# A selective scan split into two halves of the tokens, inside a two-layer kernel on eight cores

**Trace summary.** How to read it: one execution, slowest core, us unless ns; L and a number is a source line. 1 busy time by engine, 2 the same in 40 slices (tenths; PEclk the granted TensorE clock), 3 DMA queues, 4 the chain that set the end, 5 groups by cost and what they waited for, 6 DMA issues and landing times.

```text
span 690.2 us, 9275 instructions; the slowest of 8 cores (684.3 to 690.2 us)
## 1 busy us (share of the span) xinstructions
PE 524.4 (76%) x3666; PEld 343.7 (50%) x3666; DVE 481.1 (70%) x820; ACT 274.1 (40%) x341; POOL 270.5 (39%) x186
## 2 busy tenths in 40 slices
PE   3999068999989899997979456646745565698998
PEld 3846045555545576664433143434534343575476
DVE  4157249588888525568686999999999999965001
ACT  1222001334343468645676443333343334154410
POOL 1000031399998001001112787677777667001100
PEclk9999569699999999999995756765588777599999
DMA  8914684000000000000000101001100100000001
GB/s 224 304 50 152 177 250 135 3 2 3 1 4 2 3 2 2 3 0 1 2 1 32 60 31 62 31 30 47 46 31 31 61 30 1 0 1 0 1 15 47
DMA packets 19682, 32.45 MB, mean 47 GB/s; under 512 B 4051, under 2 KB 12755, under 8 KB 19635
## 3 DMA queue, kind: packets, MB, share of 16 engines
q1 hardware_dynamic: 18406, 30.73, 14.5%
q10 hardware_dynamic: 1232, 1.12, 0.5%
HBM read 24.25 MB, written 1.21 MB: 37 GB/s over the span
## 4 chain that ended last, share of the span: by engine, by line
PE 42%; DVE 29%; issue 14%; DMA 5%; ACT 5%; SPq 3%; POOL 0%; DVEq 0%; POOLq 0%; ACTq 0%
DVE arena L1312 10%; DVE arena L1324 9%; PE PS L1553 5%; PE PS L1510 5%; DVE slots L1149 4%; PE PS L1797 4%; PE PS L1807 4%; PE PS L1523 3%; DMA arena<-arena 3%; SPq L511 2%; PE PS L1383 2%; PE PS L1782 2%; DMA arena<-in_WqT 2%; PE PS L1424 2%; PE PS L1657 2%
## 5 line engine op out<-in xcount | busy, mean ns | idle before, releaser
L1757 PE MATMUL PS<-ident,arena 128*128 128x128 f32 x512 | 101.8, 364 | 95.3 <-DVE arena L1324 68.7
L719 POOL TENSOR_TENSOR arena<-arena 128x1024 f32<-128x1024 f32 x64 | 151.6, 2371 | 56.3 <-DVE arena L1324 52.8
L1757 PEld LDWEIGHTS PS<-ident,arena 128*128 128x128 f32 x512 | 82.4, 189 | 127.6 <-DVE arena L1324 59.7
L1324 DVE TENSOR_TENSOR_SCAN arena<-PS,arena 128x1024 f32<-128x1024 f32 x64 | 145.1, 2272 | 0.0
L1149 DVE TENSOR_REDUCE slots<-PS 128x1 f32<-128x512 f32 (+1 forms) x192 | 98.6, 553 | 43.0 <-PE PS L1513 30.3
L918 ACT ACTIVATE PS<-arena,a_neg 128x1024 f32<-128x1024 f32 x64 | 71.5, 1117 | 87.6 <-DVE arena L1324 87.0
L893 ACT ACTIVATE arena<-PS 128x1024 f32<-128x1024 f32 x72 | 73.6, 1024 | 76.6 <-PE PS L1523 56.0
L1312 DVE SCALAR_TENSOR_TENSOR arena<-PS,c_t,arena 128x512 f32<-128x512 f32 x112 | 77.8, 728 | 2.1 <-PE PS L1757 1.7
L1510 PE MATMUL PS<-arena 96*128 96x512 bf16 (+1 forms) x192 | 62.7, 350 | 6.2 <-DVE slots L1149 2.7
L1523 PE MATMUL PS<-arena 99*128 99x128 bf16 x576 | 58.0, 224 | 2.2 <-DMA arena<-n_pieces 1.9
L1553 PE MATMUL PS<-arena 128*32 128x128 f32 x1152 | 53.7, 284 | 0.0
(11 more groups left out here) (237 smaller groups left out, 857.4 us busy)
## 6 DMA issues: line engine op xcount, KB each, us to landing
arena<-b_d SPq DMA_DIRECT2D x16, 512.0 KB, 3.6
arena<-arena SPq DMA_DIRECT2D x24, 256.0 KB
z_first<-in_x SPq DMA_DIRECT2D x2, 512.0 KB, 8.0
arena<-in_WqT SPq DMA_DIRECT2D x1, 1024.0 KB, 12.2
arena<-in_WkT SPq DMA_DIRECT2D x1, 1024.0 KB, 15.1
w_in<-in_WvT SPq DMA_DIRECT2D x1, 1024.0 KB, 17.7
X<-in_L_ffn_W_expT SPq DMA_DIRECT2D x1, 1024.0 KB, 13.7
w_con<-in_L_ffn_W_con SPq DMA_DIRECT2D x1, 1024.0 KB, 9.9
```

Of the source, the lines that this page charges most:

```text
L719: u_ready.step(pool.tensor_tensor(u_r[n % URING], dtx[:, d], bb[(s + 1) % 2], ALU.mult))
L1324: h_ready.step(V.tensor_tensor_scan(h_r[n % HRING], a_psum[n % 2], u_r[n % URING], 0.0, ALU.mult, ALU.add))
L1757: last = tr(PS[:, TURN_BANKS[n % len(TURN_BANKS)], d * P:(d + 1) * P], h_r[(s * DTL + d) % HRING][:, i * P:(i + 1) * P], ident[:, :])
```

**Timings so far.**

| what | value |
|---|---|
| time, median of 3 runs (lowest to highest) | 700.07 us (691.38 to 701.41) |
| the profiled execution: time, span of its slowest core | 691.98 us, 690.2 us |
| spans of the eight cores | 684.3 to 690.2 us |
| busy share of the span: PE, DVE, ACT, POOL | 76%, 70%, 40%, 39% |
| attention's output turned for half 1 (PE L1587) starts | 298.61 us |
| first scan instruction starts | 391.21 us |
| last scan instruction ends | 598.73 us |

**Reference program.**

```python
x = x + ga * attention(layernorm(x) ...)          # layer 0: latent attention, 16 heads
x = x + gb * pointwise_ffn(layernorm(x) ...)      # layer 0: 64 x 16 relu network
h = layernorm(x) * (1 + ca) + sa                  # layer 1: selective scan, 512 channels, 16 states
xr, z = split(h @ W_in.T)
xs = silu(causal_conv(xr, taps=4) + conv_b)
dt_r, b, c = split(xs @ W_x.T)
dt = softplus(dt_r @ W_dt.T + b_dt)
for t in tokens:                                  # h: (512, 16)
    h = exp(dt[t] * a) * h + dt[t] * xs[t] * b[t]
    y[t] = (h * c[t]).sum(states) + D * xs[t]
x = x + ga * ((y * silu(z)) @ W_out.T)
x = x + gb * butterfly_ffn(layernorm(x) ...)      # layer 1: 256 -> 1024 -> gelu -> 256
```

**Patch.** The scan becomes two scans of 512 tokens, each of 64 instructions. The final state of every channel is copied (`h_last`) and starts the second scan; the convolution keeps three columns of half 0 (`xr_last`). The whole front of half 0 is placed beside the attention, the first scan beside the front of half 1, and the second scan beside half 0's out-projection, norm and feed-forward. Two of four token tiles of each half are now summed on TensorE (before one of eight). All 16 terms of the relu network go to TensorE (before 10); the multiplication by `D`, before on VectorE, is done by matmuls with diagonal matrices; `dt_ready` and `dtx` move from VectorE to GpSimd, and the stores from ScalarE's queue to SyncE's.

```diff
-    J_PE = J - 6
-    HRING, URING, ABANKS, OUT_BANKS = 7, 4, (4, 6), (4, 5)
-    SCALED, TURN_BANKS, SUM_BANKS = (4,), (0, 1, 2), (3,)
+    TILES = S * DTL
+    HRING, URING, A_BANKS, TURN_BANKS = 2 * DTL, 4, (4, 5), (6, 7)
+    SUMMED, SUM_BANKS = (1, 3), (2, 3)
+    ADDED = [i for i in range(TH) if i not in SUMMED]
-    FRONT_STEP, RATE, LATE = LEAD + half_ends[-3] + LAG + 3, 2.20, 55
-    GIVES_WAY = ((0, 0, 1), (51, 53, 2.0), (64, 86, 2.0), (70, 96, 1.5), (84, 117, 2.5))
+    FRONT_STEP, RATE, LATE = LEAD + half_ends[-3] + LAG + 3, 3.60, 90
+    SCAN_AT, SCAN_STEP = LATE, 1.60
         def place(h, p):
-            if h:
-                return LATE + p
-            first, at, rate = [way for way in GIVES_WAY if p >= way[0]][-1]
-            return at + rate * (p - first)
+            return LATE * h + p
+        def at_scan(n):
+            return SCAN_AT + SCAN_STEP * n
+        def after_scan(h, n):
+            return at_scan((h + 1) * TILES + n)
...
@@ GpSimd
+                    dt_ready[h].step(pool.tensor_tensor(dt_t[h][d], dt_t[h][d], sp_e[h][d], ALU.add))
+                    dtx_ready[h].step(pool.tensor_tensor(dtx[h][d], dt_t[h][d], xs[h][:, d, :], ALU.mult))
+            def inputs():
+                for n in range(NH * TILES):
+                    yield at_scan(n) - 3
...
+                    u_ready.step(pool.tensor_tensor(u_r[n % URING], dtx[h][d], bb[s % 2], ALU.mult))
@@ ScalarE
+            def decays():
+                for n in range(NH * TILES):
+                    yield at_scan(n) - 2
...
+                    a_ready.step(A(whole(A_BANKS[n % 2]), dt_t[h][d], ACT.Exp, scale=a_neg[:, s:s + 1]))
+            def scaled_states():
+                for s in range(NH * S):
+                    for j, i in enumerate(SUMMED):
+                        yield at_scan((s + 1) * DTL + 1 + i)
...
@@ VectorE
-                d_read[h].step(V.tensor_tensor(y_s[:, h * TH + i], whole(DBANKS[i % 2]), d_all[:, :], ALU.mult))
+            def scans():
+                for n in range(NH * TILES):
+                    yield at_scan(n)
...
+                    first = h_last[:, at // DTL, at % DTL:at % DTL + 1] if h else 0.0
+                    h_ready.step(V.tensor_tensor_scan(state(n), whole(A_BANKS[n % 2]), u_r[n % URING], first,
+                                                      ALU.mult, ALU.add))
+            def added_states():
+                for s in range(NH * S):
+                    for j, i in enumerate(ADDED):
+                        yield at_scan((s + 1) * DTL + 1 + i) + 0.1
...
@@ TensorE
+            def turned_states():
+                for s in range(NH * S):
+                    for i in range(TH):
+                        yield at_scan((s + 1) * DTL + i) + 0.1
...
+            def summed_states():
+                for s in range(NH * S):
+                    for j, i in enumerate(SUMMED):
+                        yield at_scan((s + 1) * DTL + 2 + i) + 0.2
...
+                        y_summed.step(mm(bank, ident[:, :], scaled_t[j], start=(s % S == 0), stop=(s % S == S - 1)))
+            def tail(h):
...
+                for f in range(FT):
+                    yield after_scan(h, 16.5 + 2.4 * (f // 2))
...
+            parts = due([steps(h) for h in range(NH)] + [turned_states(), summed_states()] + [tail(h) for h in range(NH)])
```

More of the change, by code:

```diff
@@ L289, in adaln_kernel @@
[L289 to L310, removed]
+        def tiles_at(at, n):
+            return [part(at + HALF * i, HALF) for i in range(n)]
@@ new lines, in adaln_kernel @@
+        yT = [tiles_at(0, CT), tiles_at(16384, CT)]
+        xs = [part(at, DTL * HALF).rearrange("p (d t) -> p d t", d=DTL) for at in (0, 17408)]
+        temps = [[part(first + i * QU, QU) for i in range(6)] for first in (2048, 19456)]
+        s0, g0 = ([f[n] for f in temps] for n in range(2))
+        r0 = [f[2:] for f in temps]
+        sp_e = [tiles_at(2048, DTL), tiles_at(19456, DTL)]
+        sp_c = [[cos[:, i * HALF:(i + 1) * HALF] for i in range(2)], tiles_at(21504, 2)]
+        x_rows = [part(25232, HALF, rows=XR), part(22672, HALF, rows=XR)]
@@ new lines, in adaln_kernel @@
+        dt_t = [tiles_at(8192, DTL), tiles_at(0, DTL)]
+        dtx = [tiles_at(10240, DTL), tiles_at(2048, DTL)]
+        y_s = [tiles_at(4096, len(ADDED)), tiles_at(23184, 1) + tiles_at(24720, 1)]
+        bb = tiles_at(5120, 2)
+        u_r = tiles_at(6144, URING)
+        h_all = part(12288, HRING * HALF).rearrange("p (r d t) -> p r d t", r=2, d=DTL)
+        yg, ygT = tiles_at(19456, 2), [v.rearrange("p (d t) -> p d t", d=DTL) for v in tiles_at(20480, 2)]
+        gl = [part(at, FT * HALF).rearrange("p (f t) -> p f t", f=FT) for at in (8192, 12288)]
@@ L397, in adaln_kernel @@
         b_out = [count(f"b_out_{h}", 1, 16) for h in range(NH)]
[L398 to L405, removed]
+        bb_in = [count(f"bb_in_{i}", S, 16) for i in range(2)]
+        a_ready = count("a_ready", NH * TILES)
+        u_ready = count("u_ready", NH * TILES)
+        h_ready = count("h_ready", NH * TILES)
+        h_T = count("h_T", NH * S * TH)
+        h_kept = count("h_kept", S)
+        y_added = count("y_added", NH * S * len(ADDED))
+        y_scaled = count("y_scaled", NH * S * len(SUMMED))
+        y_summed = count("y_summed", NH * S * len(SUMMED))
         z_psum = count("z_psum", NT)
@@ L566, in _, with store @@
                 wait(x_rows_ready[h], 1)
-                b_out[h].step(sp.dma_start(b_d[:, half_cols(h)], x_rows[R:R + S, half_cols(h)]))
-            for h in range(NH):
+                b_out[h].step(sp.dma_start(b_d[:, half_cols(h)], x_rows[h][R:R + S, :]))
                 wait(b_out[h], 1)
[L571 to L577, removed]
+                for s in range(S):
+                    n = h * S + s
+                    if n >= 2:
+                        wait(u_ready, (n - 1) * DTL)
+                    bb_in[n % 2].step(sp.dma_start(bb[n % 2], b_d[s, half_cols(h)].partition_broadcast(P)))
+            def store(n):
+                h, at = divmod(n, TH // 2)
+                wait(x_added[h], TH + 2 * at + 2)
+                x_stored[n].step(sp.dma_start(t["out"].rearrange("(i p) c -> p i c", p=P)[:, 2 * n:2 * n + 2, :],
+                                              X[:, 2 * n:2 * n + 2, :]))
+            for n in range(NT // 2):
+                store(n)
+            for c in x_stored:
+                wait(c, 1)
         @block.gpsimd
@@ L721, in _ @@
-            pool.wait_ge(u_ready.sem, u_ready.at(S * DTL))
-            for h in range(NH):
-                pool.wait_ge(ln_hT[3][h].sem, ln_hT[3][h].at(CT))
+                    wait(dt_corr[h], d + 1)
+                    wait(dt_max[h], d + 1)
+                    dt_sum[h].step(pool.tensor_tensor(dt_t[h][d], dt_t[h][d], sp_c[h][d % 2], ALU.add))
+                for d in range(DTL):
+                    yield place(h, 85 + 0.5 * d)
+                    wait(dt_ln[h], d + 1)
+                    wait(dt_sum[h], d + 1)
+                    dt_ready[h].step(pool.tensor_tensor(dt_t[h][d], dt_t[h][d], sp_e[h][d], ALU.add))
+                    wait(dt_ready[h], d + 1)
+                    dtx_ready[h].step(pool.tensor_tensor(dtx[h][d], dt_t[h][d], xs[h][:, d, :], ALU.mult))
@@ L726, in _, with last_states @@
+            def last_states():
+                for s in range(S):
+                    yield at_scan((s + 1) * DTL) + 0.3
+                    wait(h_ready, (s + 1) * DTL)
+                    h_kept.step(pool.tensor_copy(h_last[:, s, :], h_all[:, s % 2, :, HALF - 1]))
+            def tail(h):
+                yield after_scan(h, 16)
+                wait(ln_hT[3][h], CT)
                 rows = X[:, half_tiles(h), :]
@@ L728, in _ @@
                                                   ALU.add))
+            advance(due([steps(h) for h in range(NH)] + [inputs(), last_states()] + [tail(h) for h in range(NH)]),
+                    DONE - 1)
         @block.scalar
@@ L815, in steps @@
             def steps(h):
-                cols = half_cols(h)
                 yield place(h, 2)
@@ L829, in steps @@
                 wait(s0_ready[h], 1)
-                for j in range(J_PE):
-                    yield place(h, 24 + j)
+                for j in range(J):
+                    yield place(h, 24 + 0.6 * j)
                     if j >= 4:
@@ L863, in steps @@
                     wait(dt_corr[h], d + 1)
-                    dt_ln[h].step(A(sp_e[d][:, cols], sp_e[d][:, cols], ACT.Ln, bias=1.0))
+                    dt_ln[h].step(A(sp_e[h][d], sp_e[h][d], ACT.Ln, bias=1.0))
+                for n in range(len(ADDED)):
+                    yield place(h, 84.5 + 2 * n)
+                    wait(d_psum[h], n + 1)
+                    d_read[h].step(A(y_s[h][n], whole(FRONT[h][n % 2]), ACT.Copy))
+                for i in range(TH):
+                    yield place(h, 88 + 2 * i)
+                    wait(z_psum, h * TH + i + 1)
+                    z_kept.step(A(z_tiles[h * TH + i], whole(FRONT[h][i % 2]), ACT.Copy))
```

(180 more changed lines are left out.)

455 lines of the change are left out of this document (129 added, 326 removed).

**Effect.** Change in run time: +3.6%.

The changed kernel took 717.14 us (713.96 to 720.86) against 700.23 us (691.38 to 701.41) for the kernel before: a ratio of 1.0357, 95% interval 1.0299 to 1.0415. It was slower, where faster was forecast. In the first measurement most cores of the changed kernel had a granted TensorE clock of 0.84 to 0.88, in the second most had 0.90 to 0.92, and the slowest core sets the time.

What follows compares the result with a forecast made beforehand. VectorE and TensorE were taken as about even in each scan phase. Attention and front 0 to 327 us, scans of about 145 and 130 us and a 50 us tail summed to 652 us, range 622 to 692.

Steps and rivals of the forecast that it cites:

- the two scan phases: First scan with half 1's front about 145 us, second scan with half 0's tail about 130, VectorE and TensorE about even.
- the start of the first scan: Attention with half 0's front beside it ends at 327 us, lengthened by about 28 us of TensorE work.
- the last half's tail: After the second scan, half of the 91 us tail with its chain of norm and stores remains: 50 us.
- The strongest way to the other side: Fixed order makes scan tiles wait on every engine; both phases 175 us, kernel 727 us; slower by over 2% had 0.11.
- VectorE's part of the scan: VectorE's scan work falls from 223 us to 197: about 150 for 128 half-length scans plus 47 for accumulations.
- its work in the front: Beside the scans, half 1's front adds about 28 us of VectorE work and half 0's tail 12.
- The sums on TensorE: In the scan, 64 sums instead of 16 cost TensorE up to 105 us, before 26.4, beside 102 us of transposes.

**Why the prediction was wrong.**

**The main cause.** For the scan ScalarE makes one exponential per scan instruction, and the kernel has room for two of them ahead of the scan. The change puts the functions of the fronts and of the feed-forward (Silu, Ln, Gelu) between these exponentials in ScalarE's one order, and each change between one of these functions and the exponential costs a table load of 1.283 us: 27 in the kernel after, 18 of them during the two scans; 12 before, none during the scan. With copies in their place (an Identity for half 0's Gelu), which take as long as the functions, 3 loads were left and every other instruction stayed: the changed kernel then took 683.62 us, 0.9852 of the kernel before; as it is, with its table switches, it took 708.07 us in the same measurement, 1.0187 (the second of the two; 698.32 us for the kernel before). The same replacement in the kernel before took off 1.5 us (ratio 0.9978), where the nine loads that went had stood outside the scan. The loads thus account for the whole loss in that measurement and for a small gain that they hid. By stages, on the cores with a clock of 0.90 or more (medians of these), the replacement brought the first scan forward by 7 us (some loads of half 0's front stand between exponentials of the attention) and shortened the two scan phases by 6 and 8 us; the tail stayed.

The Trainium skill's page "ScalarE: Activation LUTs", section "What ACT_TABLE_LOAD costs", gives 1283 ns for the load and another 1380 ns of drain. The trace agrees with the first number and shows no such drain: a load began at 540.32 us, right behind the ScalarE instruction that ended at 540.31 us, and the Gelu after it at 541.62 us.

**The step that failed.** The prediction added up the start of the first scan (327 us), the two scan phases (145 and 130 us) and the tail (50 us) to 652 us. The phases it took from the work of VectorE and TensorE alone, with some waiting, and it gave ScalarE no term. On a core with a clock of 0.91 they measured 151.7 and 136.8 us, and 145.7 and 128.4 us without the switches: the two terms fit a kernel that has no table loads in its scan. That they fit so closely is partly luck, since without the switches VectorE is still busy only 123.9 and 108.5 us of them.

**Two more terms were too small, and by more.** The first scan was put at 327 us, by adding 28 us of matmul work to the attention. On that core the attention ended later by about that (its last score matmul began at 322.4 us, before at 292.2), and between its first score matmul and its last, which lay 34 us further apart, TensorE was busy 25 us more and idle 10 us more. But the end of half 0's front is a chain which has to be over before the first scan, and the scan began at 342.8 us. Even without switches it began at 338.6, after 10.6 us in which VectorE did 0.02 us of work and GpSimd 10.29. For the last half's tail 50 us were put, from half of 91; it took 61.7 us, about the same without switches (62.2). TensorE's work in the tail fell from 85.0 to 48.9 us, but the time in which TensorE did nothing there rose from 6.5 to 12.8 us. These two terms missed by 16 and 12 us, the two phases by 7 each: that is the way from 652 to the 693 us of that core. Fastest core against fastest core, the loads are 18 us of it, 4 of them before the first scan; without them the sum is 675 us, and the forecast was still 23 us short.

**The strongest way to the other side** was said to be a fixed order in which scan tiles wait on every engine, with only two banks for the turned tiles and TensorE at a low clock: phases of 175 us each and 727 us. The waiting in order was right, its size and its places were not: the phases were 151.7 and 136.8 us, the scan waited 6.9 us for the turned tiles against 23.2 us for the exponential, and with most of the sums on TensorE cut to 8 columns the phases took 151.9 and 134.7 us.

**What was right.** VectorE's part of the scan was put at 197 us and is 201.8. With its work in the front (28) and the tail (12) that makes 127 and 115 us in the two phases, where VectorE was busy 124 and 109. The sums on TensorE were bounded at 105 us and took 77.8.

**What stays open.** In the first measurement the ratio was 1.0357, in the second 1.0187, and the higher one went with a granted clock of 0.84 to 0.88 instead of 0.90 to 0.92 on most cores. Two cores of one execution of the changed kernel show where such time goes. At the same clock of 0.87 the first scan phase took 151.8 and 151.7 us. In the second phase the clock was 0.83 on one and 0.96 on the other, and it took 142.3 against 136.8 us; in the tail 0.76 and 0.90, and it took 69.2 against 61.8 us; the first scan had begun 6 us later. That is the 19 us between their spans. With the copies in place, too, the second phase took 140.9 us on a core at 0.86 and 128.4 on one at 0.98. So the second phase and the tail get longer with a lower TensorE clock, and the table loads need not be all of the 1.0357; why the clock was lower stays open. Nor was it tried how the 12 us at the first scan's start and the 12 us in the tail, which remain without the switches, could be had, or whether room for more than two exponentials would hide the loads.

**What to carry to other kernels.**

Before a stage is laid over a loop, list the functions that each asks of ScalarE. Here the same functions cost 1.5 us in loads where their stages stood before and behind the loop, and about 23 us where they were interleaved with its exponentials, with a pair of loads at each change. Whether a load hurts should depend on how much work is queued ahead of the engine that waits: here two buffered exponentials (2.46 us of scan) against 3.8 us for a switch there, a pair of Gelus, and the switch back. This is read from the timeline; a deeper queue was not tried. And an overlay can fill only the idle time of the engine that bounds the loop: the fronts had kept VectorE busy for 69.94 of 92.60 us already.

**What the runs showed of the hardware.**

With less work on TensorE its granted clock, a mean over each stretch, was lower: with the sums of the states cut to 8 of 512 columns it was 0.78 instead of 0.96 in the second phase, and from 350 to 494 us, within the first phase, it was 0.79 to 0.82 instead of 0.87 to 0.89 on all eight cores. The matmuls of the sums themselves were busy 42 us less (72.4 to 30.1 us), but TensorE's busy time in the two phases fell by only 21 us (221.5 to 200.0), while the transposes beside them rose from 83.8 to 97.2 us. Part of what the cut saved was thus given back, and how busy TensorE looks depends on its clock as well as on its work.
